# GpSimd's slab-key rows ahead of its first gather, and a later first slot, in a six-layer graph network

**Profiler page.** How to read it: one execution, slowest core, us unless ns; L and a number is a source line. 1 busy time by engine, 2 the same in 40 slices (tenths; PEclk the granted TensorE clock), 3 DMA queues, 4 the chain that set the end, 5 groups by cost and what they waited for, 6 DMA issues and landing times.

```text
span 4211.1 us, 71467 instructions
## 1 busy us (share of the span) xinstructions
PE 3737.5 (89%) x27314; PEld 2103.5 (50%) x27314; DVE 2100.3 (50%) x6816; ACT 1411.3 (34%) x2661; POOL 2860.9 (68%) x2936
## 2 busy tenths in 40 slices
PE   2788888988899899999888989899888899999999
PEld 1665444544445444454444544445444465656566
DVE  8677666544446343352213522135211377777766
ACT  5455545300024000140002400024000277777777
POOL 7655565666656666566665666656666579999997
PEclk9899999999999999999999999999999999999999
DMA  7343344456633544335543355433554400000000
GB/s 221 99 136 119 113 131 152 129 193 229 211 117 108 167 163 154 124 117 167 168 155 128 120 168 168 154 124 120 167 167 155 135 23 11 21 21 11 20 10 14
DMA packets 209332, 516.84 MB, mean 123 GB/s; under 512 B 36664, under 2 KB 140680, under 8 KB 202464
## 3 DMA queue, kind: packets, MB, share of 16 engines
q0 software_dynamic: 88976, 239.58, 19.3%
q1 hardware_dynamic: 120016, 272.62, 17.9%
HBM read 422.75 MB, written 89.29 MB: 122 GB/s over the span
## 4 chain that ended last, share of the span: by engine, by line
PE 68%; issue 11%; DVE 8%; ACT 7%; another core or an unknown queue 4%; POOL 1%; DMA 0%; SPq 0%; POOLq 0%; ACTq 0%; DVEq 0%
PE bank L1285 39%; PE bank L2551 5%; PE bank L2534 5%; PE bank L1322 4%; PE bank L2519 4%; PE bank L1398 3%; PE bank L1088 2%; PE bank L2184 2%; ACT z L2256 2%; ACT h L2590 1%; ACT slab L1032 1%; DVE ohk L879 1%; DVE ohl L878 1%; ACT f L2591 1%
## 5 line engine op out<-in xcount | busy, mean ns | idle before, releaser
L1285 PE MATMUL bank<-slab,pieces 128*128 128x510 fp8e4 (+7 forms) x9996 | 2363.0, 365 | 125.8 <-issue 115.1
L1625 POOL DMA_INDIRECT sg<-pieces_d,ssrc x1405 | 1341.1, 955 | 847.6 <-PE bank L1322 415.1
L1285 PEld LDWEIGHTS bank<-slab,pieces 128*128 128x128 f16 x9996 | 848.2, 98 | 810.8 <-issue 239.2
L2016 DVE TENSOR_SCALAR so<-iota,skey 128x57 f16<-128x57 f16 (+27 forms) x1405 | 319.5, 257 | 895.8 <-PE bank L1322 781.0
L1528 ACT ACTIVATE z<-bank,prm,ct 128x510 f32<-128x510 f32 (+3 forms) x130 | 94.9, 749 | 1443.7 <-DVE st L1522 866.3
L1625 POOL DMA_INDIRECT sgm<-pieces_d,ssrc x405 | 385.8, 952 | 207.7 <-issue 100.0
L1322 PEld LDWEIGHTS bank<-so,sg 128*128 128x128 f16 x5620 | 349.0, 97 | 341.5 <-issue 95.7
L1322 PE MATMUL bank<-so,sg 128*128 128x57 f16 (+27 forms) x5620 | 387.4, 183 | 65.1 <-issue 63.9
L2809 POOL TENSOR_SCALAR btmp<-bob,rw 128x256 f32<-128x256 f32 (+1 forms) x343 | 394.4, 1150 | 33.5
L2590 ACT ACTIVATE h<-bank,fscale 128x512 f16<-128x512 f32 (+2 forms) x416 | 314.8, 757 | 189.0 <-PE bank L2534 188.8
L1032 ACT ACTIVATE slab<-bank 128x490 fp8e4<-128x490 f32 x405 | 274.1, 688 | 283.6 <-PE bank L1088 242.2
(11 more groups left out here) (358 smaller groups left out, 3977.2 us busy)
## 6 DMA issues: line engine op xcount, KB each, us to landing
slab<-slabs SPq DMA_DIRECT2D x35, 3123.8 KB
pieces_d<-pieces SPq DMA_DIRECT2D x60, 512.0 KB
sg<-pieces_d,ssrc POOLq DMA_INDIRECT x1405
slabs<-slab SPq DMA_DIRECT2D x7, 3123.8 KB
slab<-slabs SPq DMA_DIRECT2D x5, 2940.0 KB
mx<-xnorm SPq DMA_DIRECT2D x24, 512.0 KB
ws<-L_ffn_W_dram SPq DMA_DIRECT2D x32, 256.0 KB
sgm<-pieces_d,ssrc POOLq DMA_INDIRECT x405
```

Of the source, the lines that this page charges most:

```text
L1285: ins = pe.matmul(psD[half][:, c0:c1], PC[:k, a, c:c + P], v[:k, a, c0:c1], start=(r == 0), stop=(r == 97))
L1625: pool.indirect_dma_start(out=SG[j % ring_of(l)][:, :], out_offset=None, in_=d_H[:, :], in_offset=bass.IndirectOffsetOnAxis(ap=SI[:, j:j + ...
L2016: dve.tensor_scalar(SO[j % ring_of(l)][:, 0:w], iota[:, 0:w], SK[:, j:j + 1], None, ALU.is_equal).then_inc(s_soh, 1)
```

**Timings so far.**

| | before |
|---|---|
| time, median of three | 4212.83 us |
| the profiled execution | 4215.02 us |
| span in its profile | 4211.1 us |
| TensorE matmul busy | 3737.5 us (89%) |
| VectorE busy | 2100.3 us (50%) |
| ScalarE busy | 1411.3 us (34%) |
| GpSimd busy | 2860.9 us (68%) |
| granted TensorE clock, mean | 0.983 |
| chain that ended last | PE 68%, issue 11%, DVE 8%, ACT 7% |

**Reference program.**

```python
edge_index = jnp.stack([src, dst])
xn = _layernorm(x, axis=-1)
x = x + gnn(xn, edge_index, ...) + mix(xn[None], ...)[0]
x = x + ffn(_layernorm(x, axis=-1)[None], ...)[0]

def gnn(x, edge_index, W1, b1, g1, be1, W2, b2, g2, be2):
    src, dst = (edge_index[0], edge_index[1])
    h = x
    for layer in range(6):
        agg = jax.ops.segment_sum(h[src], dst, num_segments=6250)
        z = h + agg
        z = z @ W1[layer] + b1[layer]
        z = jax.nn.relu(_batchnorm(z, g1[layer], be1[layer]))
        z = z @ W2[layer] + b2[layer]
        z = _batchnorm(z, g2[layer], be2[layer])
        h = z if layer == 5 else jax.nn.relu(z)
    return h
```

**Patch.**

`pool_start` makes all six rows of slab keys (1 to 6), where it made 1 to 3; rows 4 to 6 are no longer made in the middle of the gathers. VectorE's bits and the turns on TensorE and ScalarE of rows 4 to 6 stand earlier in the lists. The slots of layer 0 begin at step 130 of the first dense chunk in place of step 56, and end at the same step; they are spaced (1336 - 130) / 355 steps apart, where it was (1336 - 56) / 355.

```diff
@@ start_order
-    return out + win(20, 36) + [("keys", 3)] + win(36, BLOCKS[0][0])
+    return out + win(20, 36) + [("bits", 4), ("keys", 3)] + win(36, BLOCKS[0][0])
@@ side_work, l == 0
         add(0, "fetch_first")
-        add(4, "bits", 4)
-        add(40, "keys", 4)
-        add(50, "bits", 5)
-        add(90, "keys", 5)
-        add(100, "bits", 6)
-        add(140, "keys", 6)
+        add(0, "bits", 5)
+        add(16, "keys", 4)
+        add(18, "bits", 6)
+        add(56, "keys", 5)
+        add(100, "keys", 6)
         add(STEPS * (ND0 - 1) + 174, "flag_sum")
         add(STEPS * (ND0 - 1) + 188, "flag_end")
-        g0, g1 = 56, STEPS * ND0 - 36
+        g0, g1 = 130, STEPS * ND0 - 36
@@ pool_start
-        for w in range(1, 4):
+        for w in range(1, DTILES):
             pool_keys(w)
@@ pool_layer
-            if kind == "bits":
-                pool_keys(i)
-            elif kind == "y" and i == 0:
+            if kind == "y" and i == 0:
                 pool_y(l)
```

**Estimate beforehand.** The prediction took TensorE to set the pace where the change acts, stopping for gathers issued late. Its terms, -22 + 8 + 2 = -12 us, gave 4201 us, with a range of 4189 to 4213 us.

**Outcome.** The edit hardly moved the run time (+0.16%).

The changed kernel takes 4221.12 us in the median of 38 runs (4210.26 to 4232.88), the kernel before 4213.32 us (4207.32 to 4224.91). The ratio is 1.0016, with an interval of 1.0011 to 1.0022: slower by 0.16%, about 8 us. The profiled execution took 4223.58 us, with a span of 4219.7 us, where it was 4211.1 us.

What follows compares the result with a forecast made beforehand.

Steps and rivals of the forecast that it cites:

- TensorE stops for gathers that were issued late: First dense chunk: GpSimd issues gather 8 only after key row 5, at 122.32 us; TensorE idles 16.7 us in two stretches.
- used up the first eight slots: First dense chunk: TensorE was said to have finished the first eight slots by the time gather 8 was issued, 122.32 us.
- Eight gathers are there in time, and nothing stands between the gathers after that: First dense chunk: first gather near 118 us, first slot near 140 us, so eight gathers ready; no key rows between later ones.
- About 22 us at stake, 8 us returned: First dense chunk: 16.7 us idle and about 5 us of lowered clock to save; 8 us lost again to shrinking lead and slab 0.
- Some 20 narrow slots move; I allow 2 us: Slots moved from the first chunk into later ones, where TensorE does the same matmuls: 2 us added.
- The way to the slower side that was named: Gathers starve TensorE from 140 us, a 17 us stall returns whole, denser later slots delay windows by 8 us: 4221 us.

**Why the prediction was wrong.**

**The outcome and its main cause.** The change made the kernel 8 us slower (4221.12 and 4213.32 us). The main cause: a gather that GpSimd issues while TensorE runs dense matmuls holds back what TensorE signals to the other engines, and the change only moved such gathers. By the two traces the first dense chunk took 15.7 us less, and the six dense chunks behind it, which took over some 19 of its slots (a slot is one gather of 128 rows, one one-hot and four matmuls), took 19.2 us more; the dense part began 2.8 us later, and 2.3 us came behind layer 0, where the traces of this case differ by up to 10 us anyway. The larger part of the 19.2 us is the gathers' doing: with plain loads from SyncE in their place the same move cost 7.6 us.

The first chunk could have saved more. The change holds back the first gathers until all key rows are made, so ten of them go out in one burst from 120.66 to 133 us, on top of the running dense part, where TensorE, VectorE and ScalarE all come to stand still. With only these ten replaced by plain loads from SyncE the changed kernel took 4207.89 us, 11.8 us less (give or take 5 us) with each against its own runs of before, and TensorE was busy for 12.00 of 12 us between 126 and 138 us where it had been for 6.55. With the slots late but the key rows where they had been, so that eight gathers were out before the dense part began, the kernel took 4208.36 us.

**"TensorE stops for gathers that were issued late": wrong, and the step that failed first.** In the trace of before, the packets of the tenth and eleventh gathers had landed by 126.1 and 127.3 us, 6 and 11 us ahead of their matmuls. Nor had TensorE "used up the first eight slots" when the next gather was issued at 122.32 us: it had started five of them, started the eighth at 124.97 us, and the ninth's rows had landed by 124.9 us, ahead of their matmuls at 126.79 us. What came late was the signal of matmuls: ScalarE was released up to 10.3 us after the recorded end of the matmul it waited for. With all gathers of layer 0 replaced by plain loads of as many bytes this was 0.04 us for every copy that waited, and the kernel took 4083.44 us, 128 us less than the kernel before. The prediction read from VectorE and ScalarE being idle that none of them was the cause, which was right, and took late gathers as the only thing left. That GpSimd's issue of a gather could itself be the burden was not thought of, although in both stalls GpSimd was the busiest engine (7.57 of 12 and 8.49 of 13 us), and the full stretch between them is the one in which it made a key row in place of gathers.

**"Eight gathers are there in time, and nothing stands between the gathers after that": right, and no gain by itself.** All ten gathers had landed by 134.5 us and the first slot's matmuls started at 150.06 us. But with the key rows moved ahead alone the kernel took 4216.04 us against 4211.33 us, and chunk 1 began at 189.9 us where it was 187.8.

**"About 22 us at stake, 8 us returned": near the mark in chunk 0 by luck.** The two terms leave 14 us, and chunk 0 took 15.7 us less. But it did so because it has some 19 slots less to do and one of two bursts of gathers is gone, not because gathers came in time; and the stall from 126 to 138 us, which the 22 us counted as saved, stayed for the greater part (6.55 of 12 us busy, 4.64 before).

**"Some 20 narrow slots move; I allow 2 us": the term that was mis-sized most.** It measured 19.2 us. The prediction counted the same matmuls on either side. But a slot costs far more than its matmuls in these chunks: with 20 of the 355 slots left out, all else in place, the kernel took 4198.52 us, 20.6 us less than with them, about 1 us a slot, where its four matmuls are 0.28 us (387.4 us for 5620 of them in the whole kernel, four to a slot). With plain loads the move of 19 slots cost 7.6 us, 0.39 us a slot, which is much nearer to the matmuls' own time. In chunk 0 the saving of these slots was already within the 22 us at stake, so it was counted as a gain and its other side was left out.

**Left out: the start.** The dense part begins 2.8 us later. VectorE is busy without a pause at that time, and GpSimd's fourth key row now runs beside its one-hots; those of 245 columns take 427 ns in the mean between 85 and 122 us where they took 362:

```profile
L878 DVE TENSOR_SCALAR ohk<-iota,keys 128x245 f16<-128x245 f16 x63 | 26.5, 427 | 0.0
```

The kernel before, over the same stretch:

```profile
L879 DVE TENSOR_SCALAR ohk<-iota,keys 128x245 f16<-128x245 f16 x69 | 24.7, 362 | 0.0
```

Most of it comes before 98 us, where the kernel before gathers (422 and 329 ns); later both kernels make key rows (439 and 387 ns). VectorE's two bit instructions of row 4, 0.57 us, now stand ahead of the dense part, too.

The Trainium skill, page "SBUF — State Buffer", section "SBUF: two separate sides", says that VectorE, in some of its modes, and GpSimd share one pair of ports under an exclusive lock. These rows agree with it in direction; no run here separates the lock from other causes.

**The way to the slower side that was named** (a stall that stays whole, denser slots that delay windows by 8 us, 4221 us in all) met the time by luck, not by its parts: the stalls were shortened, and the later chunks lost 19 us.

**What stays open.** The plain loads differ from the gathers in two ways: SyncE's queue instead of GpSimd, and consecutive rows instead of scattered ones. Which of them frees TensorE's signals wasn't tried. The ends of matmuls are modelled in the profile, so it isn't shown where between a matmul's start and its signal the time goes; what the trace shows is that TensorE started later matmuls before the signal of an earlier one rose. The same page, under the same heading, says that TensorE's and ScalarE's ports wait for nobody and that compute and DMA can't slow each other; no port of theirs would then explain a release 10.3 us late, and the runs show no other path.

**What to carry to other kernels.**

Work that is moved off a stall must be priced where it lands, by what one unit of it costs there with everything that hangs on it, not by its engine time: here about 1 us and not 0.28 us for a slot. When all compute engines stand still and only GpSimd gathers, compare the recorded end of a matmul with the start of the instruction that waits for it. Where the release is late, try fewer gathers (20 left out gave 20.6 us here) or earlier ones: the run that let the first eight go out before TensorE's dense part started was 10.8 us faster than the one that held them back. A key row that makes GpSimd pause between gathers did not hurt here.

**What the runs showed that was not expected.**

- GpSimd's gathers on top of dense matmuls delay what TensorE signals: 120 copies of ScalarE in the changed kernel were released over 1 us late, 237.1 us in sum, and none with plain loads (longest 0.04 us).
- The eight gathers that the kernel before issues from 88 to 98 us, ahead of the dense part, cause next to no delay: the nine copies that ScalarE starts in that time start 0.04 to 0.14 us behind their matmuls. Gathers beside window matmuls alone are thus not enough.
- The gathers of layer 0 cost either kernel over 130 us as against plain loads of as many bytes: 137.5 us in the kernel before (4211.85 and 4074.33 us) and some 136 us in the changed one, in which TensorE is then busy for 96% of chunks 1 to 6 and the DMA rate is 158 GB/s, not 123.
- The granted clock followed the stall and did not cause it. In the changed kernel the first late release comes at 123.44 us and TensorE stands still from 125.4 us; the clock is full (1.00, the level of 2.4 GHz) until 127.7 us and at 0.5, the level of 1.2 GHz, from there to 138.0 us. With the ten plain loads it stayed at 1.00 in the same stretch.
